# Values of the chosen tokens: 128 tokens as the stationary operand in place of 64

**Profiler page.** One profiled execution on the slowest core, in us unless ns is written; L12 is line 12 of the kernel. 1 busy time (PEld: TensorE's weight loads), 2 busy tenths in 40 slices (PEclk: granted clock), 3 DMA queues, 4 the chain that ended last, 5 costly groups with the idle time before them and its releaser, 6 DMA issues.

```text
span 954.5 us, 42464 instructions
## 1 busy us (share of the span) xinstructions
PE 844.2 (88%) x17785; PEld 698.5 (73%) x17816; DVE 685.8 (72%) x2189; ACT 618.0 (65%) x1300; POOL 32.0 (3%) x72
## 2 busy tenths in 40 slices
PE   6999669999999999999999888987766799999985
PEld 3444559999999999999999787764555566666653
DVE  2336466777777777777777669555969999999993
ACT  2545546666666665666666545636976788888895
POOL 0000000000000000000000000000001111111110
PEclk9999989999999999999999999987958999999997
DMA  8500000000000000000000005030000000000001
GB/s 328 221 1 0 2 2 4 3 3 0 0 0 0 0 0 0 0 0 0 0 0 3 3 4 200 4 135 2 2 0 2 2 24 22 14 19 22 22 23 34
DMA packets 10491, 26.22 MB, mean 27 GB/s; under 512 B 1072, under 2 KB 7472, under 8 KB 9264
## 3 DMA queue, kind: packets, MB, share of 16 engines
q1 hardware_dynamic: 10416, 25.13, 7.1%
HBM read 20.93 MB, written 4.19 MB: 26 GB/s over the span
## 4 chain that ended last, share of the span: by engine, by line
PE 34%; DVE 34%; issue 10%; ACT 9%; DVEq 2%; ACTq 0%
PE bank L626 17%; PE bank L670 7%; DVE small L1962 3%; DVE area_x L1968 2%; DVE shi L821 2%; DVE h L818 2%; ACT area_s L708 2%; ACT tc L715 2%; DVE area_x L1941 2%; PE bank L1235 2%; PE bank L1321 1%; DVE area_x L846 1%; DVE res L863 1%; DVE small L1994 1%; ACT area_x L729 1%
## 5 line engine op out<-in xcount | busy, mean ns | idle before, releaser
L626 PE MATMUL bank<-shi,area_h 128*128 128x64 f16 x4096 | 198.2, 194 | 8.7 <-DVE shi L821 8.6
L626 PE MATMUL bank<-area_x,area_w 128*128 (+1 forms) x6144 | 201.6, 193 | 4.7 <-issue 3.6
L626 PEld LDWEIGHTS bank<-shi,area_h 128*128 128x128 f16 x4096 | 188.0, 98 | 10.7 <-DVE shi L821 9.5
L626 PEld LDWEIGHTS bank<-area_x,area_w 128*128 128x128 f16 x6144 | 190.8, 98 | 6.1 <-issue 5.5
L708 ACT ACTIVATE area_s<-bank,tiny 128x256 f32<-128x256 f32 x256 | 107.0, 469 | 113.4 <-PE bank L626 112.1
L626 PE MATMUL bank<-slo,area_h 128*128 128x64 f16 x2048 | 137.6, 193 | 0.0
L626 PEld LDWEIGHTS bank<-slo,area_h 128*128 128x128 f16 x2048 | 125.4, 98 | 0.0
L670 PE MATMUL bank<-area_x,area_w 128*128 128x256 f16 x576 | 75.0, 282 | 20.9 <-DVE area_x L846 18.3
L818 DVE SCALAR_TENSOR_TENSOR h<-area_s,tc 128x128 f32 (+1 forms) x128 | 37.3, 291 | 59.3 <-ACT tc L715 59.3
L670 PEld LDWEIGHTS bank<-area_x,area_w 128*128 128x128 f16 x576 | 54.2, 101 | 31.2 <-DVE area_x L846 20.2
L803 DVE SCALAR_TENSOR_TENSOR area_s<-area_s 128x128 f32<-128x128 f32 x128 | 36.7, 287 | 54.6 <-ACT area_s L708 54.6
(11 more groups left out here) (266 smaller groups left out, 1602.9 us busy)
## 6 DMA issues: line engine op xcount, KB each, us to landing
h<-in_xt SPq DMA_DIRECT2D x8, 512.0 KB, 12.6
out_xt<-res SPq DMA_DIRECT2D x16, 256.0 KB, 2.5
area_w<-in_wqkv SPq DMA_DIRECT2D x1, 3072.0 KB, 11.2
area_x<-in_low SPq DMA_DIRECT2D x8, 256.0 KB, 11.9
h<-in_wh SPq DMA_DIRECT2D x2, 1024.0 KB, 14.6
h<-in_wx SPq DMA_DIRECT2D x2, 1024.0 KB, 15.6
area_s<-in_wsm SPq DMA_DIRECT2D x2, 768.0 KB, 8.2
area_h<-in_wo SPq DMA_DIRECT2D x1, 1024.0 KB, 11.3
```

Source lines behind the costliest of these rows:

```text
L626: mm = pe.matmul(gbank(l, s)[:, b * N:(b + 1) * N], w[:, k, b * P:(b + 1) * P], src(k), start=False, skip_group_check=True, stop=(last and ...
```

**Old kernel.**

- median of three runs: 954.49 us (950.64 to 954.92)
- the profiled execution: 956.29 us, span 954.5 us
- PE / DVE / ACT busy: 844.2 / 685.8 / 618.0 us
- line 1235, queries and keys: 128 recorded matmuls of 256 columns, 15.8 us busy, 610.0 to 632.8 us
- line 1246, values: 256 recorded matmuls of 64 columns, 9.2 us busy, 611.8 to 633.9 us

**Reference program.**

```python
def _forward(x, Wg, Wq, bq, Wkv, bkv, Wo, bo, ln_g, ln_b):
    ...
    hg = jnp.take_along_axis(h[:, None, :, :], idx[..., None], axis=2)
    hg = jnp.transpose(hg, (1, 0, 2, 3))
    q = jnp.einsum('hbcd,hde->hbce', hg, Wq) + bq[:, None, None, :]
    kv = jnp.einsum('hbcd,hde->hbce', hg, Wkv) + bkv[:, None, None, :]
    k, v = jnp.split(kv, 2, axis=-1)
    att = jnp.einsum('hbid,hbjd->hbij', q, k) * scale
    p = jax.nn.softmax(att, axis=1)
    av = jnp.einsum('hbij,hbjd->hbid', p, v)
    ao = jnp.einsum('hbid,hde->hbie', av, Wo) + bo
    ...
```

**Modification.** The two column halves of the result (64 tokens each) become one product with 128 stationary tokens. The number of value products falls from 128 to 64, and with it passes and weight loads from 256 to 128 each. Each load has 128 columns in place of 64; each pass still moves 64 columns. Banks, signals and order stay.

```diff
             for hf in range(2):
                 for j in range(2):
                     h = 2 * m + j
-                    for s in range(2):
-                        for k in range(KB):
-                            mm = pe.matmul(bank[2 + m // 2 % 2][64 * s:64 * s + 64,
-                                                               256 * (m % 2) + 128 * hf + 64 * j:][:, 0:DH],
-                                           chosen_tokens(k, h, 128 * hf + 64 * s, 64), wqkv[:, h, k, 2 * DH:3 * DH],
-                                           start=(k == 0), stop=(k == KB - 1))
+                    at = 256 * (m % 2) + 128 * hf + 64 * j
+                    for k in range(KB):
+                        mm = pe.matmul(bank[2 + m // 2 % 2][:, at:at + DH], chosen_tokens(k, h, P * hf, P),
+                                       wqkv[:, h, k, 2 * DH:3 * DH], start=(k == 0), stop=(k == KB - 1))
             if m % 2:
                 mm.then_inc(sg("v_ps"), 1)
```

**Forecast.** TensorE was taken as the bound where the change acts; eight value blocks at 0.78 us more each add 6.2 us, all reaching the kernel's end, for 960.7 us, range 955 to 965 us (slower by over 0.5%: 0.68).

**Outcome.** The edit cost 0.78% of the run time.

| | before | after |
|---|---|---|
| median | 954.70 us (4 runs, 950.64 to 955.68) | 960.24 us (4 runs, 957.26 to 961.81) |
| ratio, 95% interval | | 1.0078 (1.005 to 1.0106) |
| the profiled execution | 956.29 us, span 954.5 us | 957.26 us, span 955.5 us |
| PE busy | 844.2 us | 852.7 us |
| values, line 1246 | 256 passes | 128 passes |

A forecast was written before the change was run, and what follows sets the result against it.

The forecast's parts named there:

- TensorE is the bound where the change acts: From 610 to 636 us the chain of waits runs through TensorE: per head pair 1.73 us queries and keys, 0.93 us values.
- A float32 pass with 128 stationary columns takes about 0.107 us: New value passes: the weight load sets the period, not hidden behind 64 moving columns; two other lines gave 0.106 and 0.112 us.
- A 64-column pass takes 29 ns: Value blocks before the change: 32 passes with 64 stationary columns take 0.93 us, 29 ns a pass.
- the sum: Value blocks: 16 x 0.107 = 1.71 us in place of 0.93 us, 0.78 us more each, eight blocks 6.2 us.
- Eight blocks cost 0.78 us each, 6.2 us in all: Value stage: each block takes 1.71 us in place of 0.93 us, 6.2 us more over eight blocks.
- What the blocks lose goes from the end of the stage to the end of the kernel: Behind the value stage: the whole loss reaches the kernel's end, as nothing running beside the blocks ends later.
- its way to the other side: TensorE's 3.6 us issue stop at 635.9 us goes with 256 fewer instructions, loads half hidden (3 us): about 954 us, not slower.

**Why the prediction was right, and where its sum was not.**

The measured cause: before, the two 64-token halves of a value block ran beside each other in the two column halves of the TensorE array; the change put one load of 128 columns, every 0.112 us, in the place of two loads side by side, which together took 0.058 us (0.93 us for 16 such pairs). With the products of one half of the array left out of the kernel before, a pair of heads still took 2.66 us; with as many products spread over both halves it took 2.19 us.

*TensorE is the bound where the change acts.* Right. Its matmuls carry the chain of waits there in both kernels, and the stage from the first queries to the second score products grew with them, from 24.17 to 32.57 us.

*A float32 pass with 128 stationary columns takes about 0.107 us, because its load sets the period.* Right. It took 0.112 us, which is what another line of the kernel, with 128 stationary columns and a single moving one, had shown in the trace before. With 16 moving columns in place of 64, a block fell only from 1.93 to 1.89 us.

*A 64-column pass takes 29 ns.* Right as a mean of the kernel before, so the sum could use it; but it is no property of one pass. With one half of the array alone the loads came every 69 ns, and with both by turns a block of 16 took 0.47 us. The Trainium skill says in "TensorEngine Tiling (Array Packing)", Key Properties, that different tiles of the array can load weights and multiply in parallel. The 2.66 us (one half) and 2.19 us (both by turns) agree with it.

*Eight blocks cost 0.78 us each, 6.2 us in all.* Mis-sized; this is the step that missed. A block cost 1.00 us more (1.93 against 0.93), and the untouched queries and keys 0.80 us more in all, so the stage grew by 8.4 us. Part of the gap of 2.2 us is the pass (0.112 in place of 0.107 us, 0.6 us in all). The larger part is the going between 64-column and 128-column work, which the sum put at nothing: 0.14 us in each of the eight value blocks and 0.20 us in each of the four query and key blocks that had come straight behind values, 1.9 us in all; 0.4 us of smaller pieces went. Putting the values of two pairs together, every product kept, took 1.03 us off the stage. The same section of the Trainium skill says that a change of tiling mode drains the engine; the 0.35 us that going there and back costs, and the 0.39 us in which the load side stands idle ahead of the first 128-column load agree.

*What the blocks lose goes from the end of the stage to the end of the kernel.* Only in part, and this made up for what the sum had missed: of 8.4 us, 3.0 us came back by the end of the output products, and 5.4 us were left (5.5 us in the medians, 954.70 to 960.24 us; the interval of the ratio, 4.8 to 10.1 us, doesn't tell 5.4 from 8.4 us, so this rests on one trace of each kernel). TensorE's stop of issue behind the stage shrank from 3.62 to 1.77 us, and a pair of output products that had begun at the lower clock (granted clock 0.51, 2.90 us) ran in 2.04 us; why the clock rose earlier isn't shown. The forecast named the stop as its way to the other side, with the number of instructions as the reason; but the stop stayed behind the 29th pass of the weighted values. With the last layer's loads put later in both kernels, the stops are alike (1.66 and 1.61 us) and the kernels 9.4 us apart by their medians. So about 2 us of the stop before the change came from the loads beside it. The traces show how, though no run isolates it: the stop ends 1.3 to 1.6 us after a 16 KB packet of a DMA queue that carries instructions has landed, and this packet started 2.06 us behind the first packet of the loads before the change, and 0.17 us ahead of it after. With 16 moving columns in place of 64, passes and order as after, it started 0.14 us behind the loads, and the stop was 3.36 us. Which comes first is a matter of tenths of a microsecond, went both ways with the new passes, and had no part in the forecast: that these 1.85 us came back was luck.

So 960.7 us was near 960.24 us because two errors of opposite sign, -2.2 us in the stage and +3.0 us behind it, nearly cancelled: that it came so near is luck. The direction and the main cost were not.

**What to carry to other kernels.**

Fewer, wider products are no gain by their number. Where half-width products already fill both halves of the array, merging two of them turns loads that run side by side into one that takes about twice as long as they did together (0.112 against 0.058 us here, in float32), and with few moving columns (64 or fewer here) that load is the period. Price a product by the distance between equal products in the trace, take it from a line of the same width, and add the cost of changing width where the neighbours have another; then look behind the stage for stops whose length hangs on what is loaded beside them.

**What the runs showed of the hardware.**

- Two column halves of the array worked beside each other although they changed only every four passes and all rows were in use: a pair of heads took 2.66 us with 32 value passes on both halves, the same with 16 on one half, and 2.19 us with 16 on both by turns.
- A float32 load of 128 columns set a period of passes of 0.112 us at full clock whether 1, 16 or 64 columns moved behind it; two loads of 64 columns in the two halves came in 2 x 29 ns.
- Going from 64-column to 128-column work and back cost 0.35 us, part of it in the products that the change hadn't touched (1.73 to 1.93 us).
- One stop of TensorE's issue, always behind the 29th pass of the weighted values, took from 1.6 to 3.6 us in the kernels that compute the whole, and 3.4 to 5.2 us in those that leave out values; with the 3 MB loads moved away it was 1.6 to 1.7 us in both. In all eight traces it ended 1.3 to 1.6 us after a 16 KB packet of a DMA queue that carries instructions had landed; where the loads started ahead of that packet, the stop was 3.36 us or longer, and elsewhere 2.45 us or shorter.
